# Releasing product banks singly, two weight chunks ahead of two transposes, and block 1's latents behind the fourth product of block 0

**Trace summary.** How to read it: one execution, slowest core, us unless ns; L and a number is a source line. 1 busy time by engine, 2 the same in 40 slices (tenths; PEclk the granted TensorE clock), 3 DMA queues, 4 the chain that set the end, 5 groups by cost and what they waited for, 6 DMA issues and landing times.

```text
span 2439.4 us, 43343 instructions; the slowest of 8 cores (2435.0 to 2439.4 us)
## 1 busy us (share of the span) xinstructions
PE 2408.5 (99%) x15388; PEld 1473.0 (60%) x15388; DVE 1461.8 (60%) x2462; ACT 625.5 (26%) x926; POOL 503.5 (21%) x465
## 2 busy tenths in 40 slices
PE   9889999999999999999999999999999999999999
PEld 4445556765745566557755555676575556665774
DVE  6676665565477655654557766555547765565544
ACT  4332222221222222222212222222222222221221
POOL 0022212121212122212212221212112221221220
PEclk9999999999999999999999999999999999999999
DMA  6414333242144434331324433324214433432121
GB/s 214 102 30 93 81 87 70 44 87 61 27 105 89 85 70 87 78 70 27 87 61 89 94 85 81 71 43 87 61 27 108 99 72 69 87 85 64 29 51 52
DMA packets 423076, 183.56 MB, mean 75 GB/s; under 512 B 403025, under 2 KB 403153, under 8 KB 422866
## 3 DMA queue, kind: packets, MB, share of 16 engines
q1 hardware_dynamic: 421536, 180.39, 33.3%
q10 hardware_dynamic: 1330, 0.40, 0.1%
HBM read 46.54 MB, written 33.55 MB: 33 GB/s over the span
## 4 chain that ended last, share of the span: by engine, by line
PE 94%; DVE 2%; issue 1%; DMA 1%; ACT 1%; SPq 0%; DVEq 0%; POOL 0%; ACTq 0%; POOLq 0%
PE gb L350 35%; PE zb L434 10%; PE zb L439 10%; PE zb L437 10%; PE gb L367 8%; PE gb L371 8%; PE gb L369 8%; PE ub L382 2%; PE ub L407 1%; PE ub L406 1%; DMA t<-st 1%; PE zb L307 1%; DVE bst L571 1%; PE zb L308 1%; PE zb L309 1%
## 5 line engine op out<-in xcount | busy, mean ns | idle before, releaser
L350 PE MATMUL gb<-sgn,t 128*128 128x512 fp8e4 x4096 | 893.5, 380 | 11.2 <-DVE ml L719 6.7
L350 PEld LDWEIGHTS gb<-sgn,t 128*128 128x128 bf16 x4096 | 399.6, 98 | 490.4 <-issue 18.4
L434 PE MATMUL zb<-ph,hst 128*128 128x256 bf16 (+1 forms) x2304 | 603.6, 267 | 4.8 <-DVE pl L711 3.0
L437 PE MATMUL zb<-pl,hst 128*128 128x256 bf16 (+1 forms) x2304 | 603.5, 267 | 0.0
L439 PE MATMUL zb<-ph,hst 128*128 128x256 bf16 (+1 forms) x2304 | 601.9, 267 | 0.0
L1137 POOL TENSOR_TENSOR rs<-ve,mhalf 128x1 f32<-128x1 f32 x192 | 140.5, 732 | 1085.7 <-DVE ve L578 1084.4
L367 PE MATMUL gb<-mh,zh 128*128 128x512 bf16 x896 | 340.0, 379 | 6.0 <-DVE zl L644 3.8
L371 PE MATMUL gb<-mh,zl 128*128 128x512 bf16 x896 | 340.0, 380 | 0.0
L369 PE MATMUL gb<-ml,zh 128*128 128x512 bf16 x896 | 340.0, 379 | 0.0
L636 DVE SCALAR_TENSOR_TENSOR x_sb<-gb,rz,x_sb 128x512 f32<-128x512 f32 x256 | 188.6, 747 | 157.6 <-PE gb L371 114.1
L621 DVE SCALAR_TENSOR_TENSOR x_sb<-gb,rs,x_sb 128x512 f32<-128x512 f32 x256 | 191.1, 747 | 118.8 <-PE gb L350 117.8
(11 more groups left out here) (141 smaller groups left out, 1891.3 us busy)
## 6 DMA issues: line engine op xcount, KB each, us to landing
x_sb<-x_in SPq DMA_DIRECT2D x64, 512.0 KB, 3.8
y_out<-x_sb SPq DMA_DIRECT2D x64, 512.0 KB, 3.5
x_sb<-wo_t SPq DMA_DIRECT2D x5, 512.0 KB, 7.8
x_sb<-wv_n SPq DMA_DIRECT2D x5, 512.0 KB, 8.6
st<-w_t SPq DMA_DIRECT2D x4, 512.0 KB, 6.4
x_sb<-w_t SPq DMA_DIRECT2D x4, 512.0 KB, 6.0
t<-st SPq DMA_TRANSPOSE x128, 4.4
st<-wo_t SPq DMA_DIRECT2D x2, 512.0 KB, 10.7
```

Of the source, the lines that this page charges most:

```text
L350: done = pe.matmul(gb[k % 2][:, :], chunk(buf, t, c, low), sgn[:, c * C + h * 512:c * C + (h + 1) * 512], start=(low == 0 and c == 0), sto ...
L434: pe.matmul(out, keys(2 * j + kt, 0, c), ph[:, cols], start=(first and c % 4 < 2), stop=False, skip_group_check=True)
L437: pe.matmul(out, keys(2 * j + kt, 0, c), pl[:, cols], start=False, stop=False, skip_group_check=True)
```

**Old kernel.**

| what | before |
|---|---|
| time, median of 3 runs | 2441.75 us (2441.45 to 2442.81) |
| profiled execution, its own time | 2440.97 us |
| its span (slowest core; all 2435.0 to 2439.4) | 2439.4 us |
| TensorE busy | 2408.5 us (99%) |
| VectorE, ScalarE, GpSimd busy | 60%, 26%, 21% |
| TensorE busy, 60 to 80 us / 80 to 100 us | 14.75 / 18.37 us |
| granted clock there | 0.92 / 0.82 |
| TensorE busy, 140 to 160 us / 160 to 180 us | 15.43 / 16.21 us |
| granted clock there | 0.91 / 0.91 |
| DMA transpose of `hst`, issue to landing, 40 to 180 us | 4.3 us |

**Computes.**

```python
x = L0_attn_hidden_states                       # 32 x 2048 x 1024, float32
x = x + 0.5 * ffn(layernorm(x), W)              # ffn(x, W) = x @ sign(W).T
x = x + attn(layernorm(x), W_basis, W_v, b_v, W_o, b_o)
x = x + 0.5 * ffn(layernorm(x), W)

def attn(h):
    latent = h @ W_basis.T                      # rank 64
    v = h @ W_v.T + b_v                         # 16 heads of 64
    scores = latent @ latent.T / 8, causal, softmax
    y = att @ v
    return y @ W_o.T + b_o
```

**Change tried.** There are three edits. The first FFN groups, the bias and the last four products each waited for all 14 pairs of m = 0 and 1; now each waits for what reads its own bank (`product_room`, moved up unchanged). Weight chunks 22 and 23 are issued ahead of the transposes of tiles 0 and 1. In block 0 the latents of block 1 stand behind product 5 and not behind product 7, and product 3 stands behind block 1's norms and scores; VectorE's order follows.

```diff
+            def product_room(m, j):
+                if j == 0:
+                    pe.wait_ge(a_mh, 7 * m + 1)
+                    pe.wait_ge(v_ml, 7 * m + 1)
+                elif j == 1:
+                    pe.wait_ge(a_cb, m + 1)
+                elif j == 2:
+                    pe.wait_ge(a_mh, 7 * m + 2)
+                    pe.wait_ge(v_ml, 7 * m + 2)
+                    pe.wait_ge(v_t, 4 * m + 4)
+                else:
+                    pe.wait_ge(a_mh, 7 * m + 3)
+                    pe.wait_ge(v_ml, 7 * m + 3)
+                    pe.wait_ge(v_t, 4 * m + 3)
             def group_room(k):
                 if k >= 2:
                     pe.wait_ge(v_group, k - 1)
                 else:
-                    pe.wait_ge(a_mh, 14)
-                    pe.wait_ge(v_ml, 14)
+                    product_room(1, k)
             def small_room(u):
                 k = SMALL[u]
                 if k < 2:
-                    pe.wait_ge(a_mh, 14)
-                    pe.wait_ge(v_ml, 14)
+                    product_room(1, 2 + k)
                     return ub[k % 2]
...
                 behind(n, 5)
+                if n == 0:
+                    latents(1)
                 behind(n, 7)
-                if n == 0:
-                    latents(1)
-                    behind(0, 3)
                 if n < LAST:
                     norms(n + 1)
                     scores(n + 1, 0)
-                if n:
-                    behind(n, 3)
+                behind(n, 3)
                 behind(n, 4)
...
                 add_product(n, 5)
-                if 1 <= n < LAST:
-                    score_bias(n + 1)
-                add_product(n, 7)
                 if n == 0:
                     join_latents(1)
                     low_latents(1)
-                    add_product(0, 3)
-                    score_bias(1)
+                if n < LAST:
+                    score_bias(n + 1)
+                add_product(n, 7)
                 if n < LAST:
                     low_exponentials(n + 1, 0)
-                if n:
-                    add_product(n, 3)
+                add_product(n, 3)
...
-            for q in range(12, 22):
+            for q in range(12, 24):
                 weights(q)
             transpose(1, 0)
             transpose(1, 1)
-            weights(22)
-            weights(23)
             load(2)
```

More of the change, by code:

```diff
@@ L475, in _ @@
                         product(a, c, False, c == NCH - 1)
[L477 to L491, removed]
             for a in range(8, 12):
@@ L539, in _ @@
                 behind(n, 5)
-                behind(n, 7)
                 if n == 0:
                     latents(1)
-                    behind(0, 3)
+                behind(n, 7)
                 if n < LAST:
```

**Effect.** New time over old: 0.9963, so close to no change.

| what | before | after |
|---|---|---|
| time, median (3 runs before the prediction, 7 of each behind it) | 2441.75 us, then 2442.35 us | 2433.32 us |
| ratio, 95% interval | | 0.9963 (0.995 to 0.9976) |
| profiled execution, its own time | 2440.97 us | 2433.25 us |
| its span, slowest core / mean of the 8 cores | 2439.4 / 2437.1 us | 2431.7 / 2430.1 us |
| TensorE's wait ahead of the first FFN group, 8 cores | 4.7 to 7.4 us | 1.6 to 1.7 us |

The kernel is faster by 9.0 us; the interval of the ratio says 5.9 to 12.2 us.

What follows compares the result with a forecast made beforehand. TensorE is busy 99% of the span, so only its gaps in the prologue and block 0 can be won: 2441.75 - 5.0 - 3.2 = 2433.5 us, range 2430.5 to 2437.0.

Steps and rivals of the forecast that it cites:

- the prologue's term: Prologue, wait ahead of the first FFN group: starting it near 76.0 instead of 81.44 us wins 5.0 us after VectorE's limit.
- The first FFN group starts near 76.0 us, with the clock up: Prologue: with both chunks there, TensorE starts near 76.0 instead of 81.44 us; a 1.3 us gap should leave the clock up.
- The fourth group starts near 89.9 us, held by VectorE's queue: Prologue: the addition the fourth FFN group waits for, in VectorE's queue, ends near 89.8 instead of 94.76 us.
- What follows starts 5.0 us earlier: Behind the fourth FFN group: of the first group's 5.4 us, 5.0 us are kept, as VectorE's addition allows.
- the way to the other side: Longer gap ahead of fourth group and transpose wait drop the clock, VectorE's additions stall block 1: 2443 us; slower 0.03.
- The latents end 3.2 us earlier and block 1 starts 9 us behind them: Block 0: block 1's latents end near 161.9 instead of 165.1 us; block 1 starts near 171.2 instead of 174.5.
- Block 0's term: Block 0: removing TensorE's 3.0 us wait for block 1's first low exponentials, by starting its latents earlier, wins 3.2 us.

**Why the prediction was right, and where two of its terms were not.**

The forecast was 2433.5 us, as 5.0 us from the prologue and 3.2 us from block 0. The kernel took 2433.32 us. Both places were the right ones, but that the sum came out so close is in part luck: the prologue's term was 2.0 us too large for the mean core, and block 0's left out 1.7 us that the clock gave back, so that the two errors nearly cancel.

**The main cause.** The gain comes from two separate places. First, ScalarE no longer waits for the last two weight chunks, which used to be issued behind two transposes: moving the two chunks alone brought the time from 2442.4 to 2438.31 us. Second, TensorE no longer waits 3.0 us for block 1's first low exponentials: block 0's new order alone brought it to 2437.02 us. Of that, 3.2 us lie ahead of block 1's attention and 1.7 us inside it, as the clock no longer falls there. Releasing the product banks one by one added nothing that can be measured to the chunks (2437.92 us with both); it was not tried alone.

**The first FFN group starts near 76.0 us, with the clock up.** Right: 75.77 us on the slowest core, after 1.57 us of waiting, and 32 matmuls in 7.07 us.

**The fourth group starts near 89.9 us, held by VectorE's queue.** Right: the addition ended at 89.04 us instead of 94.75, and the group started at 89.18.

**What follows starts 5.0 us earlier.** This term was mis-sized. It was read from the slowest core, where the fourth group did start 5.2 us earlier when counted from the last product ahead of the FFN groups; on the mean of the cores it was 4.3 us. The fourth group now waits 2.41 us, and on six of the eight cores the clock then fell to 1.2 GHz in it, so that it took 5.15 to 5.30 us instead of 3.61; on the other two it stayed at 3.61. Measured from the last product ahead of the FFN groups to the first bias matmul behind them, the mean core won 3.0 us (23.1 to 20.1) and the slowest one 3.5 us (24.0 to 20.5), not 5.0. The prediction named this fall only as the way to the other side. Shown by taking the gap away: with the addition of the second FFN group moved ahead of the last weight sum, the same stretch took 16.5 us, no core fell to the half clock in it, and the kernel took 2429.94 us. The Trainium skill, "TensorE: Matmul & The Clock Gate", section "What's actually happening", says that the gate has only two states, half and full rate; the traces agree, with matmuls of 512 columns 0.43 us or 0.22 us apart.

**The latents end 3.2 us earlier and block 1 starts 9 us behind them.** The size was right up to the start of block 1, and one of its reasons was not at work. (The 3.2 us are the latents' end, 165.1 less 161.9; 161.9 and 9 us make 170.9, not the forecast's 171.2.) Block 1's attention did start 8.97 us behind the latents (158.38, where the next product starts, to 167.35 us), with products of TensorE covering a subtraction that still took 2.89 us. But the latents were forecast to start when the last transpose lands, and on the slowest core they did not wait for it: the two products before them ran at the half clock for longer than before (8.1 us instead of 6.5), and the transpose landed meanwhile. Where the clock recovered sooner the wait was there: 0.9 us on three cores, and up to 2.3 us with the new order alone. Either way the interval from the products ahead of the FFN groups to block 1's attention fell by 3.2 us with that order alone.

**Block 0's term stopped at the start of block 1's attention.** This is the other mis-sized term. Before, the clock fell behind the 3.0 us wait, inside the attention, on all eight cores, and the attention took 10.87 us to the next FFN group; after, it took 9.20 us on all eight. The forecast counted the wait and put the clock behind it at nothing. With block 0's new order alone the gain up to that FFN group was 4.8 us, not 3.2.

**The sum.** By the mean of the cores the three edits shortened the interval up to block 1's attention by 6.4 us (99.2 to 92.8), and up to the FFN group behind it by 8.1 us (110.1 to 102.0), beside the 8.2 us forecast. A little of this is gone by the end: on four of the eight cores TensorE's later waits for transposes of the input add up to 3.1 to 3.7 us, where they were 1.8 to 2.1 us on every core before; why is open. And the last product ahead of the FFN groups came 0.5 us later in the span on the mean core (73.7 us instead of 73.1; with block 0's order alone, which changes nothing up to there, it came at 73.9). So the spans of the profiled executions fell by 7.0 us on the mean and 7.7 us on the slowest core, and the medians by 9.0 us (5.9 to 12.2 within the interval of the ratio). One part of the difference between these is that the time is that of the slowest core: the wait for the chunks was 4.7 to 7.4 us, depending on the core, and is now 1.6 to 1.7 us on all of them, so the worst core wins more than the mean. Another is that the profiled execution of before was 1.4 us below its median. How much of it is chance stays open.

**What to carry to other kernels.**

When a wait goes away, look for what releases the work two or three steps further on: here the first group started 5.1 us earlier when counted from the products ahead of it, and a queue on VectorE, whose order had been harmless, opened a new gap of 2.4 us and a fall of the clock behind it; moving one addition ahead of one subtraction was worth another 3.4 us. The clock behind a wait is to be counted with it: the 3.0 us wait ahead of block 1's attention cost another 1.7 us inside it. A load that is ready to be issued should not stand in one queue behind transposes that wait for computed data. And a wait that varies from core to core costs its worst case, as the slowest core sets the time.

**What the runs showed of the hardware.**

The fall of TensorE's clock was not a fixed consequence of a gap. Behind the same 2.41 us wait ahead of the fourth group it fell on nine of sixteen cores, counted over the full change and the kernel with block 0's order put back, and cost 1.5 to 1.7 us where it did. Behind the 3.0 us wait ahead of block 1's attention it fell on 21 of 24 cores (all eight before, six of eight with block 0's order put back, seven of eight with the two chunks alone): the attention then took 10.6 to 12.1 us to the next FFN group, and 9.20 us on the other three. With block 0's new order alone one core came out of a 3.8 us wait at full speed (its granted clock was 1.00 for the next 8 us) and fell to the half clock only behind a second wait, of 2.28 us, ahead of its latents.

A subtraction of 128 x 512 from two operands in SBUF took 2.89 us where two GpSimd additions of 128 x 1024 started in the same moment (163.88 us); the mean of all subtractions of that line is 0.88 us. The Trainium skill, "SBUF — State Buffer", section "Who interferes with whom", says that a VectorE instruction with two SBUF inputs contends with a GpSimd instruction that reads SBUF. The trace agrees with it, with 2.88 us before and 2.89 us after; no run here took the GpSimd additions away.
